# The front part of a group in another order: keys and values first, then the input's layer norm, then the queries

## The chip, the cores and the metric

The kernel runs on one core of one Trainium2 chip. The metric is the device time of one launch in microseconds (us). The core has a matrix engine (PE), a vector engine (DVE), a scalar engine (ACT), a general engine (POOL) and a queue engine (SP) that issues most DMA transfers. They run side by side and meet at semaphores.

## The reference

For 128 sequences of 64 tokens with 128 features, one cross-attention block with 16 heads of 8 features, then a mixture of 8 experts of which each token uses 4:

```python
qp = relu(layernorm(x) @ Wq.T); kp = relu(ctx @ Wk.T); vp = relu(ctx @ Wv.T)
A = softmax(8 ** -0.5 * einsum('bqhd,bkhd->bhqk', qh, kh))      # heads of 8 features
x = x + einsum('bhqk,bkhd->bqhd', A, vh)
y = layernorm(x)
w, idx = top_k(softmax(y @ router_w), 4); w = w / sum(w)
x = x + sum_k w_k * (gelu(y @ up_w[idx_k]) @ down_w[idx_k])      # 128 -> 512 -> 128
```

All is float32; the kernel computes all 8 experts for every token and weighs them.

## The kernel before, in words

**Tiles and groups.** The 8192 tokens are 16 groups of 512. A group is eight sequences: four pairs of two (128 tokens a pair). Every matmul in float32 precision is made of three faster ones: each operand is split into a high part (`..._hi`, rounded) and a low part (`..._lo`, the rest), and `three` adds hi x hi, hi x lo and lo x hi.

**The pipeline.** `by_group` writes the whole program out, for each engine, as 18 steps (-2 to 15) of 32 slots. In step g the experts of group g run (`experts`), beside the attention of group g+1 (`back`) and the projections of group g+2 (`front`). One slot is one expert unit (128 of the 512 hidden features of one expert): up projection, gelu, split, down projection three slots later. A table of slot numbers says in which slot an engine puts the pieces of `front` and `back`; within a slot an engine has first the expert work, then `front`, then `back`. Steps -2 and -1 have no experts, steps 14 and 15 no front. Since every engine works through its list in order, a place in the list is a place in the queue behind all that stands before it.

**The front part**, the one that changes. The context `c_in` is turned by PE into `p_t` (slot `TURN_C` = 2) and split by ACT and DVE into `cT_hi`, `cT_lo`. DVE takes the moments of the input `x_in` (slot `NORM1` = 4), POOL makes one over the root (`rstd`), DVE writes the normalised `xn` (next slot), PE turns it at `TURN_X` = 7, and it is split into `xT_hi`, `xT_lo`. Then K (`K_OUT` = 10), Q (`Q_OUT` = 12) and V (`V_OUT` = 14) are computed into the same bank `p_t`; ACT and DVE take K out, DVE alone takes Q out (`q_hi`, `q_lo`), ACT alone V (`v_sb`). Each use of `p_t` waits until the use before it is read. The second layer norm, of `x1`, is in `back` and uses the same tile `xn`.

**The moves.** SP spreads K into `k_rows` and Q into `q_rows` (zero-padded layouts for the per-head products) with 16 transfers of 64 KB each. Those of K are issued at the slot behind `K_OUT`, those of Q at the slot behind `Q_OUT`; at `V_MOVE` = 18 SP issues the loads of the next context and the next input and four transfers of V. SP also stores the finished group at slot 13. K's pieces are 1 KB long, Q's 256 bytes. In steps -2 and -1 the same lists hold, but with no experts between.

**The back part** around it. At slots 0, 3, 6 and 9 PE computes the scores of pair r into `p_s`; DVE takes the row max and writes the shifted scores to `probs`; that of pair 3 (shift at slot 10) is the last before ACT's four exponentials in slot 12. PE transposes `probs` of pair r at slots 13 to 16, DVE copies `probsT` of pairs 0 and 1 (both in its slot 12) and ACT those of pairs 2 and 3; the transposes of pair 1 wait for the copy of pair 0, since they share a bank. The products with V of pairs 0 to 3 are at slots 14 to 17, and DVE divides by the sums after each. The scores at slot 0 of the next step wait for all transfers of that group's K and Q.

**Line names.** L841 to L843 are `three`, L847 is `turn`, L915 the scores, L931 the transposes of `probs`, L949 the products with V, L992 the spreading of an expert's weight; L815 and L818 are the high and low parts of the hidden units on DVE, L487 the low part on POOL, L325 the moves of K and Q.

Of the kernel before, what the change touches and what calls it, by code (L numbers as in the profile page):

```python
# [18 lines left out]
def build(nc, x, ctx_in, wq, wk, wv, router_w, up_w, down_w, out):  # L19
# [40 lines left out]

    TURN_C, NORM1, TURN_X, K_OUT, Q_OUT, V_OUT, V_MOVE = 2, 4, 7, 10, 12, 14, 18
    SCORE_EVERY = 3
    EXP = SCORE_EVERY * PAIRS
    NORM2, TURN_X2, ROUTE = 18, 22, 24
# [16 lines left out]
    with ExitStack() as stack:  # L83
# [223 lines left out]
            else:  # L307
                eng.wait_ge(h_lo_dve, len(DVE_LOW) * g + DVE_LOW.index(slot) + 1)

        def k_out(g):  # L310


            return K_OUT if begun(g) else TURN_C + 1

        def pair_bank(g, r):

            return p_u if r % 2 and not begun(g) else p_s
# [24 lines left out]
        @block.sync  # L342
        def _(sp):
            for i, w in enumerate((wk, wv, wq)):
                sp.dma_start(w_raw[:, i, :], w).then_inc(w_loaded, 16)
            sp.dma_start(r_raw[:], router_w).then_inc(w_loaded, 16)

            def load_x_c(g, odd):


                if begun(g, 4):
                    sp.wait_ge(stored, 16 * (g - 3))
                sp.dma_start(c_in[:], c_v[g]).then_inc(c_loaded, 16)
                if begun(g, 2):

                    sp.wait_ge(x1_ready, PAIRS * (g - 1))
                sp.dma_start(x_in[:, odd], x_v[g]).then_inc(x_loaded, 16)

            def front(g, odd, slot):
                if slot == 0 and not begun(g):  # L360
                    load_x_c(0, 0)

                    sp.dma_start(raw_weights().rearrange("p (e h) -> p e h", e=E),
                                 up_w.rearrange("e d h -> d e h")).then_inc(up_loaded, 16)
                    for i, raw in enumerate(raw_down()):
                        sp.dma_start(raw.rearrange("p (e c d) -> p e c d", e=2, c=CH),
                                     down_w[2 * i:2 * i + 2].rearrange("e (c p) d -> p e c d", p=P)).then_inc(dn_loaded, 16)
                if slot == k_out(g) + 1:
                    if not begun(g):
                        sp.wait_ge(k_zeroed, 1)  # L370

                    sp.wait_ge(k_hi_ready, g + 1)
                    sp.wait_ge(k_lo_ready, g + 1)
                    for s in range(S):
                        spread(sp, s, k_rows_of, k_placed)
                if slot == Q_OUT + 1:

                    sp.wait_ge(q_hi_ready, g + 1)
                    sp.wait_ge(q_lo_ready, g + 1)
                    spread(sp, 0, q_rows_of, q_placed)  # L380
                    if begun(g):
                        spread(sp, 1, q_rows_of, q_placed)
                if slot == V_MOVE:
                    if not (isinstance(g, int) and g == G - 1):
                        load_x_c(g + 1, 1 - odd)
                    if not begun(g):
                        sp.wait_ge(v_zeroed, 1 + 2 * PAIRS)
                    if begun(g):

                        sp.wait_ge(av_done, PAIRS * g)  # L390
                    sp.wait_ge(v_ready, g + 1)
                    for hp in range(2):
                        for b in range(2):
                            sp.dma_start(v_rows[SEQ * hp:SEQ * (hp + 1), :, b, hp, 0:DH * T],
                                         v_sb[SEQ * b:SEQ * (b + 1), :, hp, :]).then_inc(v_placed, 16)

            def back(g, odd, slot, beside):
                pass

            def store(g):  # L400
                sp.wait_ge(out_ready, g + 1)
                sp.dma_start(o_v[g], o_sb[:]).then_inc(stored, 16)

            def experts(g, odd, slot):
                if slot == OUT + 1 and begun(g):
                    store(g - 1)

            def drain(g):
                store(g - 1)
                sp.wait_ge(stored, 16 * G)  # L410

            by_group(sp, front, back, experts, drain)


# [83 lines left out]
        def _(act):  # L498
            def front(g, odd, slot):
                if slot == TURN_C:  # L500
                    act.wait_ge(c_turned, g + 1)
                    nc.scalar.copy(cT_hi[:], p_t[:]).then_inc(cT_hi_ready, 1)
                if slot == TURN_X:
                    act.wait_ge(x_turned, g + 1)
                    nc.scalar.copy(xT_hi[:], p_t[:]).then_inc(xT_hi_ready, 1)
                if slot == k_out(g):
                    if begun(g):

                        act.wait_ge(k_placed, S * SPREAD * g)
                    act.wait_ge(k_made, g + 1)  # L510
                    nc.scalar.activation(k_hi[:], p_t[:].rearrange("p (r b k) -> p b r k", b=2, k=SEQ),
                                         ACT.Relu).then_inc(k_hi_ready, 1)
                if slot == Q_OUT and not begun(g):

                    act.wait_ge(up_loaded, 16)
                    nc.scalar.copy(up_hi[:].rearrange("p e h -> p (e h)"), raw_weights()).then_inc(up_hi_ready, 1)
                    act.wait_ge(dn_loaded, 64)
                    for i, raw in enumerate(raw_down()):
                        nc.scalar.copy(dn_hi[:, 2 * i:2 * i + 2].rearrange("p e c d -> p (e c d)"), raw).then_inc(dn_hi_ready, 1)
                if slot == V_OUT:  # L520
                    if begun(g):

                        act.wait_ge(v_placed, 16 * 4 * g)
                    act.wait_ge(v_made, g + 1)
                    nc.scalar.activation(v_sb[:].rearrange("p r h c -> p (r h c)"), p_t[:], ACT.Relu).then_inc(v_ready, 1)
# [53 lines left out]
        def _(dve):  # L579
# [61 lines left out]
            def front(g, odd, slot):  # L641
                if slot == NORM1:
                    dve.wait_ge(x_loaded, 16 * (g + 1))
                    moments(g, 0, x_in[:, odd])
                if slot == NORM1 + 1:
                    if begun(g, 2):

                        dve.wait_ge(x2_turned, g - 1)
                    normalise(g, 0, x_in[:, odd])
# [3 lines left out]
                if slot == TURN_X:  # L653
                    dve.wait_ge(xT_hi_ready, g + 1)
                    nc.vector.tensor_tensor(xT_lo[:], p_t[:], f32(xT_hi[:]), ALU.subtract).then_inc(xT_lo_ready, 1)
                if slot == k_out(g):
                    dve.wait_ge(k_hi_ready, g + 1)
                    for b in range(2):
                        i = nc.vector.scalar_tensor_tensor(
                            out=k_lo[:, b, :, :], in0=p_t[:].rearrange("p (r b k) -> p b r k", b=2, k=SEQ)[:, b, :, :],  # L660
                            scalar=0.0, in1=f32(k_hi[:, b, :, :]), op0=ALU.max, op1=ALU.subtract)
                    i.then_inc(k_lo_ready, 1)
# [168 lines left out]
        def _(pe):  # L831
# [18 lines left out]
            def front(g, odd, slot):  # L850
                if slot == TURN_C:
                    pe.wait_ge(c_loaded, 16 * (g + 1))
                    if begun(g):

                        pe.wait_ge(v_ready, g)
                    if begun(g, 2):

                        pe.wait_ge(x2_hi_ready, g - 1)
                        pe.wait_ge(x2_lo_ready, g - 1)
                    turn(p_t, c_in).then_inc(c_turned, 1)  # L860
                if slot == TURN_X:
                    pe.wait_ge(xn_ready[0], g + 1)
                    if begun(g):

                        pe.wait_ge(cT_hi_ready, g + 1)
                        pe.wait_ge(cT_lo_ready, g + 1)
                    else:

                        pe.wait_ge(k_hi_ready, 1)
                        pe.wait_ge(k_lo_ready, 1)  # L870
                    turn(p_t, xn).then_inc(x_turned, 1)
                if slot == k_out(g):
                    if begun(g):

                        pe.wait_ge(xT_hi_ready, g + 1)
                        pe.wait_ge(xT_lo_ready, g + 1)

                    pe.wait_ge(cT_hi_ready, g + 1)
                    pe.wait_ge(cT_lo_ready, g + 1)
                    three(p_t[:], w_hi[:, 0, :], w_lo[:, 0, :], cT_hi[:], cT_lo[:]).then_inc(k_made, 1)  # L880
                if slot == Q_OUT:

                    pe.wait_ge(k_hi_ready, g + 1)
                    pe.wait_ge(k_lo_ready, g + 1)
                    pe.wait_ge(xT_hi_ready, g + 1)
                    pe.wait_ge(xT_lo_ready, g + 1)
                    three(p_t[:], w_hi[:, 2, :], w_lo[:, 2, :], xT_hi[:], xT_lo[:]).then_inc(q_made, 1)
                if slot == V_OUT:

                    pe.wait_ge(q_hi_ready, g + 1)  # L890
                    pe.wait_ge(q_lo_ready, g + 1)
                    for r in range(PAIRS):
                        tok = slice(r * P, (r + 1) * P)
                        mm = three(p_t[:, tok], cT_hi[:, tok], cT_lo[:, tok], w_hi[:, 1, :], w_lo[:, 1, :])
                    mm.then_inc(v_made, 1)

            def back(g, odd, slot, beside):
                if slot < EXP and slot % SCORE_EVERY == 0:
# [52 lines left out]
                if slot == TURN_X2:  # L951
                    pe.wait_ge(xn_ready[1], g + 1)
                    if beside:

                        pe.wait_ge(v_ready, g + 2)
                    turn(p_t, xn).then_inc(x2_turned, 1)
                if slot == ROUTE:
                    pe.wait_ge(x2_hi_ready, g + 1)
# [103 lines left out]
```

## Time and profile before

| | |
|---|---|
| median of 3 runs | 1221.6 us (1216.95 to 1224.4) |
| profiled execution | 1222.19 us |
| its span, first to last instruction | 1220.4 us |
| mean granted TensorE clock | 0.986 |
| PE busy | 1113.3 us (91%) |
| DVE busy | 963.8 us (79%) |
| ACT busy | 691.0 us (57%) |
| POOL busy | 696.3 us (57%) |
| one full step (steps 1 to 13) | 71.1 us |
| chain that ended last | PE 47%, DVE 26%, POOL 9%, issue 8%, SP's queue 5% |

Times inside the trace count from the start of the span. Step -1 begins at about 45 us, step 0 at about 90, step 8, from which most rows below are, at about 668. The clock is 2.4 GHz where the column PEclk says 1.00 and 1.2 GHz where it says 0.50; that is the case between 76 and 104 us. A bracket behind an instruction tells how long its engine was idle before it and what ended that. A row with x4 merges four instructions.

### The profile page before, as it was taken

How to read it: one execution, taken by the hardware profiler on the slowest of the kernel's cores; microseconds unless marked ns; L12 is line 12 of the kernel's file. 1: busy time of each engine (PE TensorE's matmuls, PEld its weight loads, DVE VectorE, ACT ScalarE, POOL GpSimd, SP SyncE). 2: the span in 40 equal slices, each digit the busy share in tenths (PEclk: the TensorE clock that was granted, in tenths of full speed). 3: DMA queues.
4: the chain of work that ended last, by engine and by line, in shares of the span. 5: the costliest groups of instructions: out<-in, count | busy, mean ns of one | idle time of the engine just before them, and what ended most of it. 6: DMA issues, size and time to landing. Idle time of an engine off the chain costs nothing.

```text
span 1220.4 us, 18709 instructions
## 1 busy us (share of the span) xinstructions
PE 1113.3 (91%) x5987; PEld 913.3 (75%) x5987; DVE 963.8 (79%) x1945; ACT 691.0 (57%) x1109; POOL 696.3 (57%) x550
## 2 busy tenths in 40 slices
PE   3366999999999999999999999999999999999997
PEld 2365877878787777878777787877778787877875
DVE  6546797887979788797978879797887979788776
ACT  3023666565566656556665655666565566656564
POOL 4005475664747566474756647475664747565684
PEclk9977999999999999999999999999999999999999
DMA  7454522607053360705336170523417052330000
GB/s 200 56 58 38 71 26 42 64 14 84 8 67 38 42 64 15 91 1 67 38 42 63 15 90 1 78 28 43 63 15 79 12 70 35 50 38 10 1 9 9
DMA packets 132911, 55.95 MB, mean 46 GB/s; under 512 B 86224, under 2 KB 131664, under 8 KB 132816
## 3 DMA queue, kind: packets, MB, share of 16 engines
q1 hardware_dynamic: 132432, 54.23, 34.4%
q0 software_dynamic: 384, 0.53, 0.4%
q8 instruction: 50, 0.82, 0.3%
q14 instruction: 45, 0.37, 0.1%
HBM read 12.78 MB, written 4.19 MB: 14 GB/s over the span
## 4 chain that ended last, share of the span: by engine, by line
PE 47%; DVE 26%; POOL 9%; issue 8%; SPq 5%; ACT 2%; DMA 1%; DVEq 0%; POOLq 0%; ACTq 0%
PE p_m L949 8%; POOL h_lo L487 6%; DVE h_lo L818 6%; PE p_u L841 5%; PE p_y L841 4%; PE p_s L931 4%; PE p_u L843 4%; PE p_u L842 4%; SPq L325 4%; PE p_y L843 4%; PE p_y L842 4%; DVE prod L793 3%; DVE row_max L712 3%; DVE h_hi L815 3%; DVE xn L637 2%
## 5 line engine op out<-in xcount | busy, mean ns | idle before, releaser
L487 POOL TENSOR_TENSOR h_lo<-h_full,h_hi 128x512 fp32r<-128x512 f32 x256 | 342.1, 1341 | 315.4 <-DVE h_hi L815 302.0
L565 ACT ACTIVATE h_full<-p_u 128x512 f32<-128x512 f32 x512 | 306.8, 599 | 326.8 <-PE p_u L843 314.2
L818 DVE TENSOR_TENSOR h_lo<-h_full,h_hi 128x512 fp32r<-128x512 f32 x256 | 240.7, 946 | 51.0 <-ACT h_hi L570 47.5
L841 PE MATMUL p_u<-x_hi,up_hi 128*128 128x512 f32 x512 | 217.1, 424 | 0.0
L841 PE MATMUL p_y<-h_hi,dn_hi 128*128 128x512 f32 x512 | 205.3, 401 | 11.4 <-DVE h_lo L818 10.0
L843 PE MATMUL p_u<-x_hi,up_lo 128*128 128x512 f32 x512 | 202.5, 396 | 0.0
L842 PE MATMUL p_u<-x_lo,up_hi 128*128 128x512 f32 x512 | 201.8, 394 | 0.0
L843 PE MATMUL p_y<-h_hi,dn_lo 128*128 128x512 f32 x512 | 201.8, 394 | 0.0
L842 PE MATMUL p_y<-h_lo,dn_hi 128*128 128x512 f32 x512 | 201.0, 392 | 0.0
L815 DVE CAST h_hi<-h_full 128x512 fp32r<-128x512 f32 x272 | 131.3, 487 | 25.9 <-ACT h_full L565 23.8
L570 ACT ACTIVATE h_hi<-p_u 128x512 fp32r<-128x512 f32 x240 | 142.6, 594 | 0.0
L477 POOL TENSOR_TENSOR acc<-acc,prod 128x512 f32<-128x512 f32 x96 | 136.3, 1420 | 9.3 <-DVE prod L793 9.3
L467 POOL TENSOR_TENSOR expert_p<-e_base,logits 128x8 f32<-128x8 f32 x64 | 117.6, 1855 | 35.3 <-DVE logits L744 35.3
L841 PEld LDWEIGHTS p_y<-h_hi,dn_hi 128*128 128x128 f32 x512 | 96.0, 188 | 45.7 <-issue 24.1
L949 PEld LDWEIGHTS p_m<-v_rows,probsT 128*128 128x128 f32 x1024 | 122.1, 194 | 4.0 <-issue 2.7
L949 PE MATMUL p_m<-v_rows,probsT 128*128 128x36 f32 x1024 | 122.5, 288 | 2.2 <-DVE att L702 2.2
L843 PEld LDWEIGHTS p_y<-h_hi,dn_lo 128*128 128x128 f32 x512 | 96.1, 188 | 23.5
L843 PEld LDWEIGHTS p_u<-x_hi,up_lo 128*128 128x128 f32 x512 | 96.4, 188 | 22.6
L842 PEld LDWEIGHTS p_y<-h_lo,dn_hi 128*128 128x128 f32 x512 | 96.2, 188 | 21.0
L841 PEld LDWEIGHTS p_u<-x_hi,up_hi 128*128 128x128 f32 x512 | 97.3, 190 | 13.9
L842 PEld LDWEIGHTS p_u<-x_lo,up_hi 128*128 128x128 f32 x512 | 97.4, 190 | 13.6
L915 PEld LDWEIGHTS p_s<-k_rows,q_rows 128*128 128x128 f32 x496 | 63.8, 198 | 53.2 <-issue 28.9
(131 smaller groups left out, 1616.9 us busy)
## 6 DMA issues: line engine op xcount, KB each, us to landing
k_rows<-k_hi SPq DMA_DIRECT2D x128, 64.0 KB
k_rows<-k_lo SPq DMA_DIRECT2D x128, 64.0 KB
q_rows<-q_hi SPq DMA_DIRECT2D x124, 64.0 KB
q_rows<-q_lo SPq DMA_DIRECT2D x124, 64.0 KB
c_in<-in_ctx_dram SPq DMA_DIRECT2D x16, 256.0 KB, 7.8
x_in<-in_x_dram SPq DMA_DIRECT2D x16, 256.0 KB, 8.1
v_rows<-v_sb SPq DMA_DIRECT2D x64, 64.0 KB, 5.0
out_dram<-c_in SPq DMA_DIRECT2D x16, 256.0 KB, 7.8
```

The source lines that it names most:

```text
L467: nc.gpsimd.tensor_tensor(expert_p[:, r, :], e_base[:], logits[:, r, :], ALU.pow).then_inc(powers, 1)
L477: nc.gpsimd.tensor_tensor(acc[:], acc[:] if e >= 2 else prod[:, 0, :], prod[:, e % 2, :], ALU.add).then_inc(acc_ready, 1)
L487: nc.gpsimd.tensor_tensor(h_lo[:, slot % NH, :], h_full[:, slot % NH, :], f32(h_hi[:, slot % NH, :]), ALU.subtract).then_inc(h_lo_pool, 1)
L565: nc.scalar.activation(h_full[:, slot % NH, :], p_u[:, slot % 2, :], ACT.Gelu_apprx_tanh).then_inc(h_full_ready, 1)
L570: nc.scalar.activation(h_hi[:, slot % NH, :], p_u[:, slot % 2, :], ACT.Gelu_apprx_tanh).then_inc(h_hi_act, 1)
L815: nc.vector.tensor_copy(h_hi[:, slot % NH, :], h_full[:, slot % NH, :]).then_inc(h_hi_dve, 1)
L818: nc.vector.tensor_tensor(h_lo[:, slot % NH, :], h_full[:, slot % NH, :], f32(h_hi[:, slot % NH, :]), ALU.subtract).then_inc(h_lo_dve, 1)
L841: nc.tensor.matmul(out, lhs_hi, rhs_hi, start=start, stop=False)
L842: nc.tensor.matmul(out, lhs_hi, rhs_lo, start=False, stop=False)
L843: return nc.tensor.matmul(out, lhs_lo, rhs_hi, start=False, stop=stop)
L915: mm = nc.tensor.matmul(pair_bank(g, r)[:, j // 4, j % 4 * S * SEQ:(j % 4 + 1) * S * SEQ], q_rows[:, j, r, :], k_rows[:, j, :, r, :], star ...
L949: mm = nc.tensor.matmul(p_m[:, t * w:(t + 1) * w], probsT[:, r % 2, t, :], vr[:, :, :, t], start=True, stop=True)
```

## The change

The pieces of the front part get other slots. K and V come first (slots 5 and 7), the moments of the input at slot 10 and `xn` at slot 12, its turn at slot 14, and Q last, at slot 17. K's moves are issued at slot 10 and now wait as well until the scores of the group before are computed, Q's at slot 18; the load of the next input stands directly behind them, ahead of that of the next context. No instruction of an engine is added or removed, but for waits. The diff, without its blank lines:

```diff
-    TURN_C, NORM1, TURN_X, K_OUT, Q_OUT, V_OUT, V_MOVE = 2, 4, 7, 10, 12, 14, 18
+    TURN_C, K_OUT, V_OUT, K_MOVE = 2, 5, 7, 10
+    NORM1, XN1, TURN_X, Q_OUT, V_MOVE = 10, 12, 14, 17, 18
...
-                if slot == k_out(g) + 1:
+                if slot == K_MOVE:
...
+                    if begun(g):
+                        sp.wait_ge(scores_ready, PAIRS * g)
                     for s in range(S):
                         spread(sp, s, k_rows_of, k_placed)
...
                         spread(sp, 1, q_rows_of, q_placed)
+                    if not (isinstance(g, int) and g == G - 1):
+                        load_x(g + 1, 1 - odd)
                 if slot == V_MOVE:
                     if not (isinstance(g, int) and g == G - 1):
-                        load_x_c(g + 1, 1 - odd)
+                        load_c(g + 1)
...
-                if slot == NORM1 + 1:
+                if slot == XN1:
...
-                        pe.wait_ge(v_ready, g)
+                        pe.wait_ge(q_hi_ready, g)
+                        pe.wait_ge(q_lo_ready, g)
...
+                if slot == K_OUT:
                     pe.wait_ge(cT_hi_ready, g + 1)
                     pe.wait_ge(cT_lo_ready, g + 1)
                     three(p_t[:], w_hi[:, 0, :], w_lo[:, 0, :], cT_hi[:], cT_lo[:]).then_inc(k_made, 1)
-                if slot == Q_OUT:
+                if slot == V_OUT:
                     pe.wait_ge(k_hi_ready, g + 1)
                     pe.wait_ge(k_lo_ready, g + 1)
...
+                if slot == TURN_X:
+                    pe.wait_ge(xn_ready[0], g + 1)
+                    pe.wait_ge(v_ready, g + 1)
+                    turn(p_t, xn).then_inc(x_turned, 1)
+                if slot == Q_OUT:
+                    pe.wait_ge(xT_hi_ready, g + 1)
+                    pe.wait_ge(xT_lo_ready, g + 1)
+                    three(p_t[:], w_hi[:, 2, :], w_lo[:, 2, :], xT_hi[:], xT_lo[:]).then_inc(q_made, 1)
```

DVE in a full step, slots 10 to 12, before:

```order
L659 SCALAR_TENSOR_TENSOR k_lo<-p_t,k_hi 128x256 x2
L716 TENSOR_TENSOR probs<-p_s,row_max 128x1024
L793 TENSOR_TENSOR prod<-p_y,wb 128x512
L815 CAST h_hi<-h_full 128x512 x2
L818 TENSOR_TENSOR h_lo<-h_full,h_hi 128x512
L800 TENSOR_TENSOR c_in<-p_m,x 128x512
L669 TENSOR_SCALAR q_hi<-p_t 128x512
L672 SCALAR_TENSOR_TENSOR q_lo<-p_t,q_hi 128x256 x2
L684 COPY probsT<-p_s 128x1024 x2
```

The same stretch in the changed kernel:

```order
L627 BN_STATS stats<-x_in 128x6 x4
L630 MEMSET var_eps 128x4
L632 BN_AGGR mean_var<-stats 128x2 x4
L635 TENSOR_SCALAR var_eps<-mean_var 128x4
L719 TENSOR_TENSOR probs<-p_s,row_max 128x1024
L796 TENSOR_TENSOR prod<-p_y,wb 128x512
L818 CAST h_hi<-h_full 128x512 x2
L821 TENSOR_TENSOR h_lo<-h_full,h_hi 128x512
L803 TENSOR_TENSOR c_in<-p_m,x 128x512
L640 TENSOR_SCALAR xn<-x_in,mean_var,rstd 128x128 x4
L687 COPY probsT<-p_s 128x1024 x2
```

The moments stand where `k_lo` stood, and the four `xn` where Q was taken out.

PE at the end of slot 14, before (the last of V's twelve matmuls, the transposes of pair 1, the product of pair 0):

```order
L843 MATMUL p_t<-w_hi,cT_lo 128x128
L931 MATMUL p_s<-ident,probs 128x128 x8
L949 MATMUL p_m<-v_rows,probsT 128x36 x8
L841 MATMUL p_u<-x_hi,up_hi 128x512
L842 MATMUL p_u<-x_lo,up_hi 128x512
```

The same place in the changed kernel:

```order
L846 MATMUL p_y<-h_hi,dn_lo 128x512
L850 MATMUL p_t<-ident,xn 128x128 x4
L923 MATMUL p_s<-ident,probs 128x128 x8
L941 MATMUL p_m<-v_rows,probsT 128x36 x8
L844 MATMUL p_u<-x_hi,up_hi 128x512
```

The turn of `xn` now stands between the expert's matmuls and the transposes of pair 1, in the place of V.

SP behind the last moves of K in a full step, before:

```order
L402 DMA out_dram<-c_in 128x4x128
L325 DMA q_rows<-q_hi 8x32x64 x2
...
L325 DMA q_rows<-q_lo 8x32x64 x2
L353 DMA c_in<-in_ctx_dram 128x4x128
L357 DMA x_in<-in_x_dram 128x4x128
L394 DMA v_rows<-v_sb 64x4x64 x4
```

The same place in the changed kernel:

```order
L405 DMA out_dram<-c_in 128x4x128
L321 DMA q_rows<-q_hi 8x32x64 x2
...
L321 DMA q_rows<-q_lo 8x32x64 x2
L354 DMA x_in<-in_x_dram 128x4x128
L348 DMA c_in<-in_ctx_dram 128x4x128
L397 DMA v_rows<-v_sb 64x4x64 x4
```

The order on SP differs in the two loads alone; what the transfers of Q wait for comes five slots later.

## Rows read from the trace of the kernel before

**Rows 1.** Windows of one step: us, busy (count) by engine, PEclk, DMA, GB/s

```profile
670.70:741.80 71.10, 68.37 (x376) 56.12 (x375) 58.57 (x121) 42.69 (x69) 42.70 (x34) 1.00 0.36 46
```

**Rows 2.** Timeline of PE, slots 7 to 11: start us, us, engine, line, tiles

```profile
683.78 0.40 PE L843 MATMUL p_y<-h_hi,dn_lo 128*128 128x512 f32 x1
685.97 0.66 PE L847 MATMUL p_t<-ident,xn 128*128 128x128 f32 x4 [1.79 <-DVE xn L637]
...
689.25 0.40 PE L992 MATMUL p_y<-wT,pick 128*128 128x512 f32 x1
689.76 1.11 PE L915 MATMUL p_s<-k_rows,q_rows 128*128 128x128 f32 x8
...
692.15 0.40 PE L841 MATMUL p_t<-cT_hi,w_hi 128*128 128x512 f32 x1
...
692.85 0.39 PE L841 MATMUL p_u<-x_hi,up_hi 128*128 128x512 f32 x1
```

**Rows 3.** Timeline of PE, slots 13, 14, 17 and the next slot 0

```profile
698.38 1.03 PE L931 MATMUL p_s<-ident,probs 128*128 128x128 f32 x8
...
700.81 0.30 PE L841 MATMUL p_t<-w_hi,cT_hi 128*128 128x128 f32 x1
...
702.17 1.06 PE L931 MATMUL p_s<-ident,probs 128*128 128x128 f32 x8
...
714.60 1.88 PE L949 MATMUL p_m<-v_rows,probsT 128*128 128x36 f32 x16
...
740.60 1.00 PE L915 MATMUL p_s<-k_rows,q_rows 128*128 128x128 f32 x8
```

**Rows 4.** Timeline of DVE, slots 4 to 12 and slot 19

```profile
678.84 0.85 DVE L624 BATCH_NORM_STATS2 stats<-x_in 128x6 f32<-128x128 f32 x4
...
680.35 1.21 DVE L716 TENSOR_TENSOR probs<-p_s,row_max 128x1024 f32<-128x1024 f32 x1
...
682.93 2.98 DVE L637 TENSOR_SCALAR xn<-x_in,mean_var,rstd 128x128 f32<-128x128 f32 x4 [0.98 <-POOL rstd L443]
...
690.90 1.22 DVE L712 TENSOR_REDUCE row_max<-p_s 128x16 f32<-128x1024 f32 x1 [0.27 <-PE p_s L915]
...
694.49 1.21 DVE L716 TENSOR_TENSOR probs<-p_s,row_max 128x1024 f32<-128x1024 f32 x1
...
699.20 0.67 DVE L669 TENSOR_SCALAR q_hi<-p_t 128x512 fp32r<-128x512 f32 x1
...
700.58 1.22 DVE L684 COPY probsT<-p_s 128x1024 f32<-128x1024 f32 x1
...
723.40 1.10 DVE L637 TENSOR_SCALAR xn<-x,mean_var,rstd 128x128 f32<-128x128 f32 x4
```

**Rows 5.** Timeline of POOL beside rows 4

```profile
682.80 2.51 POOL L487 TENSOR_TENSOR h_lo<-h_full,h_hi 128x512 fp32r<-128x512 f32 x2
...
698.08 1.75 POOL L477 TENSOR_TENSOR acc<-prod 128x512 f32<-128x512 f32 x1
```

**Rows 6.** Timeline of ACT, slot 12

```profile
697.04 3.90 ACT L531 ACTIVATE probs<-probs 128x1024 f32<-128x1024 f32 x4
```

**Rows 7.** Timeline of SP's queue, first moves of q, steps -1 and 2

```profile
71.71 1.28 SPq L325 DMA_DIRECT2D q_rows<-q_hi  x2
...
279.12 1.30 SPq L325 DMA_DIRECT2D q_rows<-q_hi  x2
```

**Rows 8.** Timeline of PE, step -1 and the start of step 0

```profile
73.76 1.96 PE L949 MATMUL p_m<-v_rows,probsT 128*128 128x36 f32 x16 [0.44 <-DVE att L702]
...
101.77 1.94 PE L915 MATMUL p_s<-k_rows,q_rows 128*128 128x128 f32 x8 [9.61 <-DMA q_rows<-q_lo]
```

**Rows 9.** Windows in steps -1 and 2; last two columns DMA share and GB/s

```profile
74.00:76.00 2.00, 1.72 (x16) 1.59 (x15) 0.24 (x1) 0.37 (x1) 0.15 (x1) 0.96 0.57 66
88.00:90.00 2.00, 1.17 (x6) 1.20 (x6) 0.69 (x1) 1.29 (x2) 0.00 (x0) 0.50 0.70 48
307.00:308.00 1.00, 1.00 (x6) 0.83 (x5) 1.00 (x4) 0.38 (x1) 1.00 (x2) 1.00 0.12 24
```

More of the change, by code:

```diff
@@ L308, in low_done @@
                 eng.wait_ge(h_lo_dve, len(DVE_LOW) * g + DVE_LOW.index(slot) + 1)
-        def k_out(g):
-            return K_OUT if begun(g) else TURN_C + 1
         def pair_bank(g, r):
@@ L346, in _, with load_c @@
             sp.dma_start(r_raw[:], router_w).then_inc(w_loaded, 16)
-            def load_x_c(g, odd):
+            def load_c(g):
                 if begun(g, 4):
@@ L353, in load_x_c, with load_x @@
                 sp.dma_start(c_in[:], c_v[g]).then_inc(c_loaded, 16)
+            def load_x(g, odd):
                 if begun(g, 2):
@@ L360, in front @@
                 if slot == 0 and not begun(g):
-                    load_x_c(0, 0)
+                    load_c(0)
+                    load_x(0, 0)
                     sp.dma_start(raw_weights().rearrange("p (e h) -> p e h", e=E),
@@ L505, in front @@
                     nc.scalar.copy(xT_hi[:], p_t[:]).then_inc(xT_hi_ready, 1)
-                if slot == k_out(g):
+                if slot == K_OUT:
                     if begun(g):
@@ L655, in front @@
                     nc.vector.tensor_tensor(xT_lo[:], p_t[:], f32(xT_hi[:]), ALU.subtract).then_inc(xT_lo_ready, 1)
-                if slot == k_out(g):
+                if slot == K_OUT:
                     dve.wait_ge(k_hi_ready, g + 1)
@@ L860, in front @@
                     turn(p_t, c_in).then_inc(c_turned, 1)
[L861 to L876, printed above, removed]
+                if slot == K_OUT:
                     pe.wait_ge(cT_hi_ready, g + 1)
@@ L880, in front @@
                     three(p_t[:], w_hi[:, 0, :], w_lo[:, 0, :], cT_hi[:], cT_lo[:]).then_inc(k_made, 1)
-                if slot == Q_OUT:
+                if slot == V_OUT:
                     pe.wait_ge(k_hi_ready, g + 1)
                     pe.wait_ge(k_lo_ready, g + 1)
[L885 to L891, printed above, removed]
                     for r in range(PAIRS):
@@ L953, in back @@
                     if beside:
-                        pe.wait_ge(v_ready, g + 2)
+                        pe.wait_ge(q_hi_ready, g + 2)
+                        pe.wait_ge(q_lo_ready, g + 2)
                     turn(p_t, xn).then_inc(x2_turned, 1)
```

## The prediction, made before the changed kernel ran

> **What bounds the kernel now.** I read the windows first, by step of the group loop, then PE's timeline inside one step, then DVE's beside it, and last SP's queue and the DMA windows.
>
> A full step, one that has all three parts, lasts 71.1 us; PE is busy for 68.4 of it at a granted clock of 1.00, DVE for 58.6, ACT and POOL for 42.7 each [rows 1]. So PE sets the time and only PE's idle time or PE's work can be won. The change leaves the work alone. There are 13 such steps (steps 1 to 13), all of one length.
>
> PE's timeline shows the one large wait in a step. Between the last matmul before slot 7's turn and the turn lie 2.19 us, where matmuls with 512 columns follow each other at 0.23 (three from 692.15 to 692.85): 1.96 us lost to `xn`, the normalised input [rows 2]. DVE ran those four instructions for 2.98 us beside two `h_lo` of POOL (2.51 us), where the same four take 1.10 us at slot 19 [rows 4, 5]. The other waits of PE in this step are smaller: the largest on the stretch that changes is the 0.28 us ahead of the scores at slot 9 (689.25 to 689.76 less 0.23) [rows 2].
>
> **The change, part by part.** All arithmetic is on step 8, in times of rows 2 to 6.
>
> *PE, slots 5 to 9.* The turn of `xn` goes with its wait; K comes (three matmuls, 692.15 to 692.85, 0.70 us) and V comes (700.81 to 702.17, 1.36, and 0.15 for the change of shape before it); the turn's four took 0.45 by V's 0.113 for each of its twelve [rows 2, 3]. To slot 9: +0.70 +1.51 -0.45 -1.96 = -0.20. The 0.28 at slot 9 goes too, since DVE no longer holds moments and `xn` ahead of the shift that PE waited for there. Scores of pair 3 start at 689.3 rather than 689.76. K and V themselves wait for DVE and ACT halves of the step before them that are over two slots old; I cost these waits at nothing, and if that cover is gone each is worth some tenths.
>
> *DVE, slots 9 to 12: what is late next.* The normalisation now stands in the run of DVE work that leads from those scores to the first copy of `probsT` at slot 12. Row max starts 1.14 us after the scores (690.90 less 689.76), so at 690.4; it takes 1.2; moments 1.51 (678.84 to 680.35); so the shift starts at 693.1, where it was 694.49 [rows 4]. From the shift to the first instruction of slot 12's front part it is 4.71 us (694.49 to 699.20), unchanged: 697.8. There `xn` stands in the place of `q_hi` and `q_lo` (1.38 us, 699.20 to 700.58).
>
> *The size of `xn` there* is not in the trace. From below: 1.10, as at slot 19 [rows 4]. From above: 2.98, as at slot 5. Beside it on POOL runs the add into `acc`, 698.08 for 1.75 us, now 1.4 earlier like the shift: until 698.4 [rows 5]. At slot 5 `xn` ended 0.6 us after POOL did, so here 699.0. The copy then starts at 699.0 and takes 1.22, with the hand-over 1.35: the transposes of pair 1 on PE at slot 14 can start at 700.4. The Trainium skill, "SBUF - State Buffer", section "Who interferes with whom", says that a tensor_scalar in a two-port mode and a GpSimd instruction exclude each other wholly for the length of an instruction. Slot 5's row agrees. By that rule `xn` would start only when POOL's add is over, which puts the transposes at 700.9 and makes the sum 6 us worse, 1217.
>
> *Other walls at slots 13 and 14.* PE reaches the transposes of pair 0 too early: ACT's exponentials start at 697.04 after slot 12's gelu [rows 6]; they follow PE by 0.9 us of shift and so end their first at about 696.95, where PE stands ready at 696.3. That costs 0.6 us but ends before DVE's run does. The turn of `xn`, 0.45, fits between. Hence the transposes of pair 1 at 700.4 against 702.17: 1.8 us early [rows 3].
>
> *Q at slot 17* is work that PE had behind it by then and has not now: 0.70 us, the size of K. Net per step -1.8 + 0.7 = -1.1; with 0.1 for small gaps, **-1.0 us**. `xT_lo` (0.7) on DVE at slot 14 and the two of q at slot 17 fall into DVE's idle time ahead of the reciprocals, which the attention products on PE end. Behind slot 18 nothing is moved, and PE, ACT and DVE shift together. With `xn` at 1.10 it is -1.4 (PE and ACT then bound it); with 2.98 it is 700.7 + 1.3 = 702.0 and so +0.5. 13 x -1.0 = -13; bounds -18 and +7. Steps 14 and 15 have no front part: 0. Step 0 I count at 0.
>
> *SP's queue.* K's 16 transfers leave one slot sooner; nobody waits for them. Q's 16 leave later: Q's matmuls start where the last attention product starts now (714.60, so 12.4 after the transposes of pair 1), take 0.7, DVE's two 1.4, with hand-overs 14.8. The next group's scores at slot 0, which wait for them, stand at 740.60, 38.4 after those transposes, and 0.7 more now: **24.3 us are left** [rows 3]. Needed: in step -1 the first q left at 71.71 and the scores started at 101.77, 30.1 us, with k's tail ahead until 76 (66 GB/s), so 25.8 for q alone at 48 GB/s [rows 7 to 9]. In step 2, one with slow transfers, the first q left at 279.12 and everything, the k tail, the store, q, both loads and v, was as good as down by 308 (0.12 busy), 28.9 us, so below 24.6 for q [rows 7, 9]. Mostly it fits; I add **+1 us** over the 13 steps (from 0 to 13 x 1.5). The input load and then the context load now follow q. The turn of the context is at slot 2, two slots behind the scores, and step 2's 28.9 us held both loads: 0.
>
> Here a rule weighs against the row: the Trainium skill, "DMA: Bandwidth & Descriptors", section "Why small descriptors are slow (HBM only)", says that transfers from SBUF to SBUF do not suffer from small descriptors. The trace disagrees: k went at 66 GB/s and q, in pieces of 256 bytes rather than 1 KB, at 48. By the rule q would take no longer than k, and the sum would lack its +1.
>
> *Start-up.* In step -1 PE has no experts, the scores at 101.77 waited 9.61 us for q, and q went out behind k at 71.71. Now Q stands behind the attention product of pair 2 (73.76 and 1.96), which itself comes earlier by V's 1.36: Q, DVE and issue put the first q at 76.5 to 78. Plus 25.8 is 102.3 to 103.8. From +5 (if the 30.1 hold) to -3 (at the steady steps' rate); I take **+1**. In step -2 DVE has the same order as before and V's work on PE falls into the wait for `xn`: 0.
>
> **Sum:** -13 + 1 + 1 = -11 us. Against the profiled execution's 1222.19 this is 1211.2; the median of the runs is 1221.6, 0.6 lower, within their spread. **1211 us.**
>
> **The rivals.** (1) *The whole wait comes back*: `xn` is not held up and PE is bound by ACT alone, -1.4 a step, start-up and q 0: 1222.2 - 18 = 1204. For it: at slot 12 POOL has one instruction left. Against: at slot 5 `xn` was held to POOL's end. Chance 0.17.
>
> (2) *The wait moves*: `xn` at slot 12 takes towards its 2.98, or the turn at slot 14 finds it late, so that the change does no more than carry a 2 us wait from slot 7 to slot 14. Half a gain to none, 1216 to 1226, say 1221. For it: DVE is without a gap from slot 9 to slot 12 now. Chance 0.25.
>
> (3) *Slower, by q's landing*: place, slot 0's scores; price, what q needs beyond 24.3 us. It decides from there. At step -1's 25.8 it is +1.5 -1.0 per step, +7 with start-up: 1229; at 30.1 it is +4.8 x 13, 1285. For it: step -1 itself, and q is now sent last. Against: step 2's bound. By the rule on small descriptors above this rival would have no chance. Chance 0.11.
>
> **Chances and range.** The forecast has 0.47 (1206 to 1216). About 1%, 12.2 us, is what a measurement can tell from no change: below 1209.4 or above 1233.8. Faster: rival 1 (0.17) and under half of the forecast (0.21) = 0.38. Slower: most of rival 3 but its lower end, 0.10. The rest 0.52. The range 1201 to 1226 takes in rivals 1 and 2 and leaves 0.05 below and 0.11 above; the `xn` bounds (-18, +7) give its ends.
>
> **What would show it.** Steps of 70.1 us. No wait ahead of slot 7's work on PE; the wait for DVE now a short one at slot 14, ahead of the transposes of pair 1 or the turn; the scores at slot 9 with no wait. `xn` of the input at 1.1 to 1.8 us. First q some 24 us ahead of the next scores, no DMA wait on them in most steps. Step 0's first scores at 102 to 104. Wrong: a DMA as the releaser of scores or of the turn of `c_in` in full steps, `xn` near 3 us, or PE waiting at slots 5 and 7 for `k_lo`.

## The result, and the profile after

The changed kernel takes 1210.29 us (median of 6 runs, 1208.42 to 1212.11), the kernel before beside it 1223.49 (6 runs, 1216.95 to 1225.04). The ratio is 0.99, with an interval of 0.9878 to 0.9923: faster by 1%. The forecast was 1211. The profiled execution took 1210.5 us with a span of 1208.7, at a granted clock of 0.985. Between the two medians lie 13.2 us, between the two profiled spans 11.7; the forecast of -11 started from a median of 1221.6, and the later runs of the kernel before were slower than that.

The group loop's full steps (1 to 13) last 70.06 us in the mean, 71.11 before. Step 8 begins at 663.97 here and at 669.46 in the trace of before, so times of the two compare after 5.49 is added. These are PE's places in it, from its timeline (start us, us, engine, line, tiles, and in brackets PE's idle time and what ended it):

```profile
670.58 1.11 PE L907 MATMUL p_s<-k_rows,q_rows 128*128 128x128 f32 x8 [0.16 <-DVE probs L719]
...
674.59 0.39 PE L844 MATMUL p_t<-cT_hi,w_hi 128*128 128x512 f32 x1
...
678.96 0.22 PE L844 MATMUL p_t<-w_hi,cT_hi 128*128 128x128 f32 x1
...
683.09 0.40 PE L985 MATMUL p_y<-wT,pick 128*128 128x512 f32 x1
683.32 1.00 PE L907 MATMUL p_s<-k_rows,q_rows 128*128 128x128 f32 x8
...
691.01 1.06 PE L923 MATMUL p_s<-ident,probs 128*128 128x128 f32 x8 [0.40 <-ACT probs L534]
...
693.75 0.66 PE L850 MATMUL p_t<-ident,xn 128*128 128x128 f32 x4 [0.29 <-DVE xn L640]
694.88 1.09 PE L923 MATMUL p_s<-ident,probs 128*128 128x128 f32 x8 [0.48 <-DVE probsT L687]
```

K (674.59) and V (678.96) start without a wait. The scores at slot 9 follow the matmul ahead of them at 0.23, where 0.51 lay between them before [rows 2]. What was one wait at slot 7, with a bracket of 1.79 (1.96 us from start to start), is now three short ones at slots 13 and 14: 0.40 for ACT's exponentials, 0.29 for `xn`, 0.48 for the copy of `probsT`. A bracket counts from the end of the matmul before. Matmuls of 512 columns last 0.39 us and follow each other at 0.23, so that from start to start a wait costs some 0.16 more than its bracket. The transposes of pair 1 stand 30.91 us into the step; before it was 32.71 [rows 3].

DVE in slots 9 to 12 of the same step, the run that answers to rows 4:

```profile
684.36 1.22 DVE L715 TENSOR_REDUCE row_max<-p_s 128x16 f32<-128x1024 f32 x1 [0.71 <-PE p_s L907]
685.74 0.87 DVE L627 BATCH_NORM_STATS2 stats<-x_in 128x6 f32<-128x128 f32 x4 [0.15 <-ACT h_full L568]
...
687.51 1.21 DVE L719 TENSOR_TENSOR probs<-p_s,row_max 128x1024 f32<-128x1024 f32 x1
...
692.21 1.49 DVE L640 TENSOR_SCALAR xn<-x_in,mean_var,rstd 128x128 f32<-128x128 f32 x4
693.61 1.21 DVE L687 COPY probsT<-p_s 128x1024 f32<-128x1024 f32 x1
```

and POOL beside it:

```profile
691.09 1.75 POOL L480 TENSOR_TENSOR acc<-prod 128x512 f32<-128x512 f32 x1
```

From 684.36 on DVE has next to no gap until the copy at 693.61. POOL's add ends at 692.84 and `xn` 0.86 later. Of the four instructions of `xn` the first is recorded from 692.21 to 692.92, until 0.08 behind the add; the others last 0.34 each and follow at 0.26.

SP's queue, moves of q in this step, and the scores that wait for them on PE:

```profile
709.85 1.30 SPq L321 DMA_DIRECT2D q_rows<-q_hi  x2
...
723.37 1.99 SPq L321 DMA_DIRECT2D q_rows<-q_lo  x2
725.40 0.94 SPq L354 DMA_DIRECT2D x_in<-in_x_dram  x1
```
```profile
734.02 0.67 PE L907 MATMUL p_s<-k_rows,q_rows 128*128 128x128 f32 x5
```

The first q leaves 24.17 us ahead of the scores, and they show no bracket, here and in all full steps. But there is no room to spare. By the trace's semaphore events the last transfer of q lands 19.9 to 24.2 us after the first was issued, and at the start of steps 2, 5, 7, 8, 10 and 11 it lands 0.14 us ahead of the scores, the same 0.14 as in step 0, where they wait for it. In these six steps PE is held by 0.01 to 0.15 us, too little for a bracket: its scores start 0.25 to 0.39 behind the matmul ahead of them, and 0.24 behind it in the others and in the kernel before. The start of step 5:

```profile
453.53 0.40 PE L846 MATMUL p_y<-h_hi,dn_lo 128*128 128x512 f32 x1
453.92 0.86 PE L907 MATMUL p_s<-k_rows,q_rows 128*128 128x128 f32 x6
```

In step 0 they do wait:

```profile
103.15 1.09 PE L907 MATMUL p_s<-k_rows,q_rows 128*128 128x128 f32 x4 [10.71 <-DMA q_rows<-q_lo]
```

On the spans (1220.4 and 1208.7) the books close so: 13 full steps -13.7, step 0 +0.47 (70.37 for 69.90), the start up to these scores +1.38 (103.15 for 101.77), all behind step 13 under 0.1; together -11.8.

### The profile page after: what moved, and what is told of

It is laid out like the page before. It is cut to its first block, busy times and chain, and to the rows that moved or that the text cites. A ratio compares the mean times of both kernels' runs of the same rounds, so it can differ in the third digit from the quotient of the medians.

```text
span 1208.7 us, 18678 instructions
## 1 busy us (share of the span) xinstructions
PE 1109.9 (92%) x5987; PEld 916.4 (76%) x5987; DVE 953.7 (79%) x1945; ACT 687.7 (57%) x1109; POOL 695.0 (57%) x550
## 4 chain that ended last, share of the span: by engine, by line
PE 56%; DVE 27%; issue 9%; SPq 4%; ACT 2%; DMA 1%; POOL 1%; DVEq 0%; POOLq 0%
PE p_m L941 9%; PE p_u L844 6%; DVE h_lo L821 6%; PE p_y L844 6%; PE p_u L846 5%; PE p_u L845 5%; PE p_y L846 5%; PE p_y L845 5%; PE p_s L923 4%; PE p_s L907 4%; DVE prod L796 3%; SPq L321 3%; DVE h_hi L818 3%; DVE probs L719 3%; DVE xn L640 2%
## 5 line engine op out<-in xcount | busy, mean ns | idle before, releaser
L844 PEld LDWEIGHTS p_y<-h_hi,dn_hi 128*128 128x128 f32 x512 | 96.0, 188 | 45.9 <-issue 24.2
L846 PEld LDWEIGHTS p_y<-h_hi,dn_lo 128*128 128x128 f32 x512 | 96.1, 188 | 23.5
L845 PEld LDWEIGHTS p_y<-h_lo,dn_hi 128*128 128x128 f32 x512 | 96.2, 188 | 21.1
L715 DVE TENSOR_REDUCE row_max<-p_s 128x16 f32<-128x1024 f32 x62 | 75.6, 1219 | 41.6 <-PE p_s L907 41.6
L844 PEld LDWEIGHTS p_u<-x_hi,up_hi 128*128 128x128 f32 x512 | 97.3, 190 | 13.3
```

Source lines behind the costliest of these rows:

```text
L715: nc.vector.tensor_reduce(row_max[:, r % 2], sc, AX.X, ALU.max).then_inc(max_ready, 1)
L844: nc.tensor.matmul(out, lhs_hi, rhs_hi, start=start, stop=False)
L845: nc.tensor.matmul(out, lhs_hi, rhs_lo, start=False, stop=False)
L846: return nc.tensor.matmul(out, lhs_lo, rhs_hi, start=False, stop=stop)
```

## The experiments

The runs came in groups, each beside runs of the kernel before, which had medians of 1223.59 to 1225.96. Ratios are against those. Step lengths are means over steps 1 to 13 unless said otherwise. The edits are constants of the order, in the kernel before for the first experiment and in the changed one for all others.

**1. Only the turn of `xn` one slot later, everything else as before.** It asks whether the wait at slot 7 alone was worth its length.

```
-    TURN_C, NORM1, TURN_X, K_OUT, Q_OUT, V_OUT, V_MOVE = 2, 4, 7, 10, 12, 14, 18
+    TURN_C, NORM1, TURN_X, K_OUT, Q_OUT, V_OUT, V_MOVE = 2, 4, 8, 10, 12, 14, 18
```

> The kernel before with one number changed: the turn of xn at slot 8 instead of 7; everything else stays in its old order. My theory (DVE's run of work, not PE's wait alone, sets what can be won): the wait of 1.96 us ahead of the turn shrinks to about 0.5, but the scores of pair 3 at slot 9 then wait for the shift of pair 2, which stands behind the 2.98 us of xn on DVE, and start only 0.6 us earlier. Step 70.5 us (71.1 before), time 1214. Rival (the wait ahead of the turn is itself the cost): 1.44 us a step come back, step 69.7, time 1203.

1216.81 us (1216.41 to 1218.39), ratio 0.9938 (0.9923 to 0.9953); steps of 70.55. PE's waits in step 8's middle, from its timeline:

```profile
683.94 0.66 PE L847 MATMUL p_t<-ident,xn 128*128 128x128 f32 x4 [0.45 <-DVE xn L637]
...
687.14 1.11 PE L915 MATMUL p_s<-k_rows,q_rows 128*128 128x128 f32 x8 [0.92 <-DVE probs L716]
```

The wait for `xn` fell from 1.79 to 0.45, so by 1.34. The one for DVE at slot 9, which was 0.28 from start to start before, has a bracket of 0.92 now, some 1.1 from start to start: 0.8 of the 1.34 went there. `xn` still lasts 3.02 us. The rival that wanted the wait's whole length back falls: of its 1.96 us 0.55 is to be had while `xn` lies beside POOL's work. The full change gave 1.05.

**2. Moments and normalisation at slots 7 and 8, out of DVE's run ahead of slot 12.**

```
-    NORM1, XN1, TURN_X, Q_OUT, V_MOVE = 10, 12, 14, 17, 18
+    NORM1, XN1, TURN_X, Q_OUT, V_MOVE = 7, 8, 14, 17, 18
```

> The changed kernel with the input's norm at slots 7 and 8 instead of 10 and 12, its turn still at slot 14. My theory: moments and xn leave the run of DVE work from slot 9 to slot 12, the copy of probsT of pair 0 comes 1.5 us earlier, and PE's waits of 0.29 (turn of xn) and 0.48 us (transposes of pair 1) go, while the 0.40 us ahead of the transposes of pair 0 (ACT's exponentials) stay. Step 69.2 us (70.05 in the changed kernel), time 1199. Rival (PE and ACT bound slots 13 and 14, DVE's place is chance): step stays 70.0, time 1210. Second rival: the normalisation at slot 8 holds up the row max of pair 3 and h_hi of unit 9, step 70.5 or more, time 1216.

1194.27 us (1190.81 to 1198.58), ratio 0.9753 (0.9726 to 0.9781); steps of 68.86. This is the whole of PE's waits in step 8 (engine, tile, line; what ended them; us in total, times, longest):

```profile
PE p_y L844 <- DVE h_lo L821: 0.6, 1, 0.6
PE p_s L923 <- ACT probs L534: 0.4, 1, 0.4
```

against these in the changed kernel's step 8:

```profile
PE p_y L844 <- DVE h_lo L821: 0.6, 1, 0.6
PE p_s L923 <- DVE probsT L687: 0.5, 1, 0.5
PE p_s L923 <- ACT probs L534: 0.4, 1, 0.4
PE p_t L850 <- DVE xn L640: 0.3, 1, 0.3
PE p_s L907 <- DVE probs L719: 0.2, 1, 0.2
```

Three waits on DVE are gone, brackets of 0.93 us with two decimals (0.29, 0.48, 0.16), and the steps are 1.20 shorter. So DVE's run did bind, and by more than I gave it (I expected some 0.85): the brackets leave out what matmuls overlap. From start to start the gap ahead of the turn went from 0.69 to 0.23 and that ahead of the transposes of pair 1 from 0.75 to 0.11 in step 8, which is 1.1 of the 1.2 us. `xn` at slot 8 lasts 1.11 us, between two instructions of POOL:

```profile
674.54 1.11 DVE L640 TENSOR_SCALAR xn<-x_in,mean_var,rstd 128x128 f32<-128x128 f32 x4
```

**3. Only the moments at slot 7** (`NORM1` 10 to 7, `XN1` stays at 12), to divide that gain.

> The changed kernel with the moments at slot 7 instead of slot 10; the normalization stays at slot 12. It divides what moving both to slots 7 and 8 gave (1.2 us per step): the moments' 1.5 us of VectorE time in slots 9 to 12 on the one side, the normalization's 1.11 against 1.49 us and its own 1.1 us in that run on the other. Theory (VectorE's run in slots 9 to 12 ends with the copy that the transposes of pair 1 wait for, and any 1.5 us taken out of it frees them): the waits of 0.29 for xn and 0.48 for the copy both go, also the wait for the exponentials stays at 0.4; steps of 69.0 to 69.4, median about 1198. Rival (the normalization waits for GpSimd's add, which ends at 692.8, and is lengthened by it wherever VectorE stands): xn starts up to 1.5 us earlier, lies beside more of GpSimd's add and lasts 2 to 3 us, so that half or less of the 1.5 us is left; steps of 69.5 to 69.9, median about 1204 to 1208.

1196.98 us (1195.26 to 1200.98), ratio 0.9779 (0.9753 to 0.9805); steps of 69.24. The moments carry 0.82 of the 1.20 us, the place of `xn` the rest. Of the two waits that I expected to go, that for `xn` went and 0.17 of that for the copy is left. `xn` did not come to lie beside the add, as the rival had it: it started after POOL's add ended (612.01 and 1.48). Both rows are from step 7.

```profile
614.56 1.10 DVE L640 TENSOR_SCALAR xn<-x_in,mean_var,rstd 128x128 f32<-128x128 f32 x4
```
```profile
612.01 1.48 POOL L480 TENSOR_TENSOR acc<-prod 128x512 f32<-128x512 f32 x1
```

**4. `xn` one slot earlier, at slot 11,** where POOL has two instructions left. It tests what sets the length of `xn`.

```
-    NORM1, XN1, TURN_X, Q_OUT, V_MOVE = 10, 12, 14, 17, 18
+    NORM1, XN1, TURN_X, Q_OUT, V_MOVE = 10, 11, 14, 17, 18
```

> The changed kernel with xn one slot earlier, at slot 11 instead of 12, so that it stands directly behind the high part of unit 11, which is what POOL's h_lo waits for: DVE and POOL then start together. My theory (xn is held while POOL works on its two SBUF inputs): xn takes 1.9 to 2.5 us instead of 1.49, the low part behind it is late by what xn took, and the step is 70.3 to 70.8 us against 70.05, time 1216. Rival (the length of xn does not depend on POOL): xn stays 1.1 to 1.5 us, the step 70.0, time 1210.

1234.51 us (1231.77 to 1238.39), ratio 1.0074 (1.005 to 1.0098): slower than the kernel before. `xn`, and POOL beside it:

```profile
628.58 3.06 DVE L640 TENSOR_SCALAR xn<-x_in,mean_var,rstd 128x128 f32<-128x128 f32 x4
```
```profile
628.74 1.33 POOL L490 TENSOR_TENSOR h_lo<-h_full,h_hi 128x512 fp32r<-128x512 f32 x1 [1.04 <-DVE h_hi L818]
630.02 1.29 POOL L480 TENSOR_TENSOR acc<-prod 128x512 f32<-128x512 f32 x1
```

It lasts until 0.33 us after POOL's second one: longer than the 1.9 to 2.5 I expected. The transposes of pair 1 now wait 1.60 us for the copy. Most steps last 70.5 to 70.8, as expected, but two last 72.3 and three 73.8 to 73.9, and these 12.8 us make most of what it is worse than my 1216. The same stretch of a long step (458.47 to 532.28) in windows (us from, to, length, busy and count of PE, PEld, DVE, ACT, POOL, granted clock, DMA share, GB/s):

```profile
486.00:490.00 4.00, 2.39 (x16) 1.86 (x15) 3.85 (x6) 3.97 (x6) 0.75 (x1) 1.00 0.57 66
490.00:494.00 4.00, 4.00 (x26) 3.90 (x27) 1.56 (x3) 2.00 (x5) 0.00 (x0) 0.71 0.68 98
494.00:498.00 4.00, 4.00 (x16) 3.41 (x14) 3.59 (x8) 0.60 (x1) 2.29 (x3) 0.50 0.36 56
498.00:502.00 4.00, 4.00 (x30) 3.69 (x29) 1.09 (x4) 2.10 (x3) 1.77 (x3) 0.94 0.00 0
```

Behind the 4 us in which PE was busy for 2.39, the clock fell to its lower level, 0.50, for 6.8 us (2.3 in the second window, all of the third, 0.5 in the fourth). That is 1.2 GHz for 2.4, and the step is some 3.2 us longer than those that kept 1.00, which have the same waits (1.6 and 0.4). The two steps of 72.3 had the lower level for 3.4 us. Over the 13 steps the longer `xn` cost 0.6 us each by its wait and 1.0 in clock.

**5. The queries at slot 20 and at slot 18** instead of 17: how near is the wall of q's landing?

```
-    NORM1, XN1, TURN_X, Q_OUT, V_MOVE = 10, 12, 14, 17, 18
+    NORM1, XN1, TURN_X, Q_OUT, V_MOVE = 10, 12, 14, 20, 18
```

> The changed kernel with the queries at slot 20 instead of 17: their transfers start some 5.9 us later, 18.3 us ahead of the scores that wait for them instead of 24.2. It measures what the 16 transfers of q need. If they need 24 us, as in step -1 of the changed kernel (78.87 to 103.15), every full step gets a DMA wait of about 5.9 us at slot 0: step 76, time 1287. If they need about 21 us (my estimate from step 8 and step 2 of the kernel before), 3 us a step: time 1250. Rival (they never bound anything): step 70.1, time 1211.

> The changed kernel with the queries at slot 18 instead of 17: the first q leaves some 2 to 3 us later, 21.5 to 22.5 us ahead of the scores that wait for it. With the queries at slot 20 the 16 transfers needed 20.3 to 23.5 us from the first issue to the start of the scores. My theory (the changed kernel stands less than 1 us from that wall): waits of 0.5 to 2 us for q at slot 0 in most of the full steps, step 71 to 72 us, time 1225. Rival (q has room to spare in the changed kernel, and the waits with slot 20 came from the clock that fell with them): no wait for q, step 70.1, time 1211.

At slot 20: 1365.03 us (1362.65 to 1367.18), ratio 1.1145 (1.1124 to 1.1166), steps of 79.8. From PE's waits over the whole run:

```profile
PE p_s L907 <- DMA q_rows<-q_lo: 135.6, 16, 33.5
PE p_t L850 <- DVE q_lo L675: 35.0, 15, 5.8
```

Every full step's scores wait 4.0 to 7.5 us for q, and from its first move to them it takes 20.3 to 23.5 us. So the rival that q never bound anything falls. A step is 9.7 us longer than the changed kernel's: some 6 by this wait, 2.1 by a second one that I had not foreseen (the second turn of `xn`, at slot 22, shares `p_t` with Q and waits for `q_lo`), and the rest again in clock, behind the wait:

```profile
753.90:757.90 4.00, 0.00 (x0) 0.00 (x0) 1.81 (x7) 0.00 (x0) 1.40 (x2) 0.65 0.64 58
757.90:761.90 4.00, 3.96 (x13) 3.53 (x14) 1.23 (x1) 0.60 (x1) 0.00 (x0) 0.50 0.00 0
```

At slot 18: 1248.7 us (1246.2 to 1253.67), ratio 1.0192 (1.0167 to 1.0217), steps of 72.39. Without a wait 21.1 us would lie between the first q and the scores. Of the scores of steps 1 to 14, 11 wait, up to 2.15 us, and the first q comes 21.1 to 23.4 us ahead. Two steps of 75.5 hold the lower clock (0.50 for 6.8 us behind waits of 2.06 and 2.08). Of the 43 us between its profiled span (1251.9) and the changed kernel's 13.3 are start-up: context load and v, which belong to slot 18, now stand ahead of q on SP (scores of step 0 at 116.46). I expected 1225 and counted neither of the two.

In both variants context load and v stand ahead of q on SP in the full steps too, so they differ from the changed kernel in more than q's slot. With that, q needs 20.3 to 23.5 us in them; in the changed kernel itself it needs up to 24.2 (the semaphore events above), and slot 17 leaves 24.2. In the worst steps there is no margin.

**6. In step -1 alone the queries at slot 15,** for the start-up.

```
+        def q_out(g):
+            return 15 if isinstance(g, int) and g == 1 else Q_OUT
...
-                if slot == Q_OUT:
+                if slot == q_out(g):
```

> The changed kernel, but in step -1 alone (group 1) the queries stand at slot 15 instead of 17. My theory (the scores of step 0 wait for q's transfers, which start when q is made): the first q leaves 4.9 us earlier, at 74 instead of 78.9, and step 0's scores start at 98.5 to 99 instead of 103.15, since the products of step -1 come 2.4 us later but are not on that path; time 1206. Rival (the weights of group 0 or its experts bound the start of step 0 as well): under 2 us, time 1209.

1209.04 us (1208.23 to 1213.21), ratio 0.9883 (0.9859 to 0.9908). The first q goes out at 75.53 (78.87 in the changed kernel) and step 0's scores start here:

```profile
100.94 1.94 PE L911 MATMUL p_s<-k_rows,q_rows 128*128 128x128 f32 x8 [4.23 <-DMA q_rows<-q_lo]
```

2.2 us earlier for 3.3 of q's: its 25.4 us to land are more than the 24.3 of the changed kernel, since nearer behind k. The profiled span is 2.2 us shorter (1206.5). The two medians, 1.3 apart, do not tell that from noise.

**7. Experiments 2 and 6 together, and then also the queries at slot 16.**

> Norm at slots 7 and 8 and, in step -1 alone, the queries at slot 15: the two changes that each gained something alone, together. Norm alone gave full steps of 68.85 us, the start alone brought step 0's scores 2.2 us earlier. If they add: time 1192, steps of 68.85. If the start's gain goes (step 0 bound by another chain once the steps are shorter): 1194.

> As the run before it, with the queries at slot 16 instead of 17 in all other steps: the first q leaves about 3 us earlier, 27 us ahead of its scores. My theory (with 24.2 us q just lands in time, so more room gains nothing): steps of 68.85 as with slot 17, time 1192, no wait ahead of slot 0's scores. Rival (late transfers still cost tenths in the steps that took 69.0 rather than 68.7): all steps 68.7, time 1190. Second rival (the two instructions of q on DVE at slot 16 hold up the division that the last attention product waits for): steps of 69.3 or more, time 1198.

Together: 1191.19 us (1189.11 to 1197.07), ratio 0.9728 (0.9704 to 0.9753), steps of 68.87, step 0's scores at 99.93. The gains add, and this is the best version: 19 us under the changed kernel, 2.7% under the one before. With slot 16 besides: 1192.5 (1191.88 to 1196.88), ratio 0.9736 (0.9717 to 0.9756). q then has 27.2 us, and nothing is won: all steps are 68.97. With slot 16 q lands at least 3.0 us ahead of the scores in every full step, and PE, which slot 17 holds in some steps by up to 0.15 us, is held in none (0.24 from start to start); the steps are no shorter for it. So what q's landing costs at slot 17 is too small to be won back.

## Why the prediction was right, and where its terms were off

**The wait at slot 7 goes, and DVE's run in slots 9 to 12 sets what is left: held.** I forecast the transposes of pair 1 at 700.4, which is 30.94 us into the step; they stand at 30.91. Ahead of it the shift was forecast at 23.6 and stands at 23.54, the copy at 29.5 and stands at 29.64. The three waits that replaced the old one are those named: exponentials 0.40, or 0.56 from start to start (forecast 0.6, ending before DVE's run does), `xn` and copy. (The end of the first exponentials was added up wrongly: 697.04 less 0.9 and one of four in 3.90 give 697.1, not 696.95. They came earlier than either, and nothing hung on it.) Experiments 2 and 3 show that this run binds: taking 1.5 us out of it gives 0.8 per step.

**The size of `xn` at slot 12: 1.49 us, I took about 1.2.** It lay in the bounds and in the 1.1 to 1.8 named. With 1.10 and 1.11 (nothing of POOL beside), 1.49 (the last part of one instruction) and 3.06 (two instructions) the reason stands: it ends 0.3 to 0.9 us after POOL does. The section "Who interferes with whom" of the Trainium skill's page "SBUF — State Buffer", an exclusive lock for an instruction's length, fits all of these. What did not fit was my reading of it at slot 12, that all four would still take their 1.10 once the add is over: the first was issued before and ended 0.08 behind the add, and the whole 0.86 behind it, 0.24 less. The copy's hand-over took 1.27 instead of 1.35 besides. So 1217, the time by it, was too long.

**PE, slots 5 to 9: the turn gave more than I counted.** I had slot 9's first matmul 0.20 us earlier in the step and it is 0.64. K cost its 0.70, but with it some 0.25 went around the scores at slot 6, which had waited 0.15 for DVE before, and the turn's going against V's coming gave -1.09 rather than -0.90. It changed little, since DVE's run and not PE set what follows: the scores of pair 3 came 0.9 earlier where I had 0.5, and the moments, at 1.77 instead of 1.51 and with a wait of 0.15 for ACT ahead of them, took that up.

**Q at slot 17: held.** From the transposes of pair 1 to the next scores lie 39.14 us, 38.43 before: +0.71, forecast 0.70. Per step this gives -1.05, forecast -1.0 (13.7 for 13).

**Q's landing: +1 forecast, about 0.5 measured.** The gap was forecast at 24.3 and is 24.2. Six full steps are held at it, by 0.5 us in all, which is part of the 13.7. The wall is where I saw it: one slot later 11 steps wait. That it falls at the 24.2 that happened to be left, and not half a microsecond short, is luck: the prediction's needs were 25.8 and "below 24.6", and the 24.6 is not worked out from its rows. Rival 3 was the near one. Its price at the top, 4.8 per step, would likely have been too low, because the lower clock came to waits of that length in experiment 5.

**Start-up: +1 forecast, +1.38 measured, with two errors against each other.** The first q left at 78.87, not by 78, and landed in 24.3 us, not in 25.8; so the scores at 103.15 fell into the 102.3 to 103.8. The 25.8 had k's tail in it.

**Step 0: 0 forecast, +0.47 measured.** This one was missed. Step 0 had less to give and more to pay than a full step. PE's one wait at slot 7 in the kernel before, and the longest of the three at slots 13 and 14 in the changed one:

```profile
117.40 0.66 PE L847 MATMUL p_t<-ident,xn 128*128 128x128 f32 x4 [0.75 <-DVE xn L637]
```
```profile
130.50 1.07 PE L923 MATMUL p_s<-ident,probs 128*128 128x128 f32 x8 [0.84 <-ACT probs L534]
```

So 0.75 could come back where step 8 had 1.79, and the exponentials cost 0.84 where step 8 has 0.40; with 0.28 for `xn` and 0.47 for the copy the brackets grew by 0.84. Why step 0 has these waits and step 8 others is open. In both kernels it begins at the lower clock, which lasted until 106.5 in the kernel before (not 104, as the section on its profile says) and until 108.2 in the changed one.

Sum: -11 forecast, -11.8 in the profiled spans. The full steps, with q's landing in them, gave 13.7 where I had 12, and start-up and step 0 cost 1.85 where I had 1: part of the closeness is errors that cancel. The rival that the wait only moves (1221) falls with 1.49 us of `xn`. Experiment 4 shows it alive one slot away, at 3.06 us. The rival that everything comes back (1204) falls for the same run of DVE, and experiment 2 shows that this gain and more was to be had by another place for the norm. It also corrects the bound of -1.4 per step, at which PE and ACT were to bind: with DVE's run out of the way the steps are 2.25 shorter than before.

## What to carry to other kernels

A wait on the bounding engine is worth what lies between it and the next one: list the late engine's run from there to its next hand-over before taking the wait's whole length, since of 1.96 us 0.55 was to be had alone and 1.05 with the reordering. Work that is moved away from a wait is best put where its engine idles and POOL is quiet, not into the run that feeds the next hand-over; here that was worth as much again. Before moving a producer of transfers later, compare the room left with the longest landing seen, not the mean one; one slot decided between -1% and +2%.

## What the runs showed of the hardware that I had not expected

- **A wait costs more than its length when the clock falls behind it.** Behind 4 us with PE busy for 2.39 the granted clock was 0.50 for 6.8 us in some steps of experiment 4 and 1.00 in others with the same waits; the step was some 3.2 us longer. In experiment 5, with waits of 4 to 7.5 us for q, it fell during the wait and stayed at 0.50 for 3.9 to 6.8 us behind it. The kernel before, with its wait of 1.96, kept 1.00 in its full steps [rows 1].
- **q's transfers are slow even alone.** In the changed kernel, with k down, this window has q only:

```profile
709.90:722.00 12.10, 11.45 (x53) 8.59 (x52) 10.09 (x29) 7.31 (x13) 5.36 (x5) 1.00 0.61 53
```

  53 GB/s, of which the first 1.2 us are without a packet, where k went at 66 [rows 9] and in the changed kernel at 75 (757.00 to 762.00): q's 16 moves of 64 KB are 19.8 us at 53, near the low end of the 19.9 to 24.2 measured. The Trainium skill, "DMA: Bandwidth & Descriptors", section "Why small descriptors are slow (HBM only)", excepts transfers from SBUF to SBUF from the penalty. The traces here disagree for pieces of 256 bytes against 1 KB, with 53 against 66. The two kinds of move differ in their layout too, and no run changes the piece alone.
- **Four instructions with together 512 elements in each of 128 partitions take 1.10 or 3.06 us on DVE** by what POOL does beside them, and one slot's difference in their place decided between -1% and +0.7%. One of them alone is recorded with 0.33 us. Where it met an instruction of POOL it ended 0.08 to 0.09 us behind that one (twice in step 8 of the kernel before, once in that of the changed one, twice in experiment 4).
